# Keys and values of the second and third key unit in separate products, and a query high part made by two engines

## What was changed

Units 1 and 3 compute their keys alone where the whole unit was computed. Their values are computed after the last feed-forward product, before and after the first two query transposes, in place of seven products on zeros. ACT copies these values later too, those of unit 1 before it normalizes the last chunk and those of unit 3 behind the columns of the last chunk. Three equal high parts of the queries, written by one DVE instruction, become one copy on DVE and two on ACT. The first ten score maxima use a different order of PSUM banks, since bank 1 now holds values of unit 3.

```diff
+EARLY_BANKS = (2, 3, 2, 3, 2, 3, 1, 2, 3, 1)
-WARM_KEYS = (7, 3, 8, 8)
+WARM_KEYS = (3, 8, 8)
         def unit_tile(u, j):
-            return BU_BANK[:, j * D:(j + 1) * D] if is_q(u) else P67[:, j * BANK:(j + 1) * BANK]
+            return (BU_BANK if is_q(u) else P67)[:, j * D:(j + 1) * D] if u > 0 else P67[:, j * BANK:(j + 1) * BANK]
         def value_tile(u, j):
-            return P67[:, BANK + j * D:BANK + (j + 1) * D] if u == UNITS - 1 else unit_tile(u, j)[:, D:]
+            return (BU_BANK if u == OWN_AT + 2 else P67[:, BANK:])[:, j * D:(j + 1) * D] if u > 0 else unit_tile(u, j)[:, D:]
-                        bank = (2, 3, 1)[turn % 3] if i == 0 else ...
+                        bank = EARLY_BANKS[turn] if i == 0 else ...
             def qk_scale(u):
-                dve.wait_ge(v_copied, OT * keys_before(u if u == UNITS - 1 else u + 1))
+                dve.wait_ge(v_copied, OT)
             def qk_split(u):
+                elif is_q(u):
+                    st(v.tensor_copy(high[:, :, 0, :], rows_of(ra[:, z, :])))
             def k_columns(c):
+                if c == NCH - 1:
+                    act.wait_ge(values_ready, 1)
             def values_in(u):
-                if u == UNITS - 1:
-                    act.wait_ge(values_ready, 1)
+                if u > 0:
+                    act.wait_ge(values_ready, keys_before(u))
             def unit_in(u):
-                if not is_q(u):
+                if u == 0:
                     values_in(u)
             unit_in(3)
+            other_highs(2)
+            roots(3)
             mid_part(2)
-            roots(3)
             query_in(0, 0)
             query_in(0, 1)
+            values_in(1)
             apply_last_keys()
             k_columns(3)
+            values_in(3)
             other_highs(3)
             squares(4)
             def unit(u, tiles=range(OT)):
-                cols = slice(0, D) if is_q(u) else slice(D, 3 * D)
+                cols = slice(0, D) if is_q(u) else slice(D, 2 * D if u > 0 else 3 * D)
-            def last_unit(cols, at, done):
+            def values(u):
+                if u == UNITS - 1:
+                    pe.wait_ge(v_copied, OT * keys_before(u - 1))
+                elif u == OWN_AT + 2:
+                    pe.wait_ge(qn_done, u)
                 for j in range(OT):
                     for k in range(KD):
-                        ins = mm(P67[:, at + j * D:at + (j + 1) * D], ..., w_qkv[:, k, cols], ...)
+                        ins = mm(value_tile(u, j), ..., w_qkv[:, k, 2 * D:3 * D], ...)
+                ins.then_inc(values_ready, 1)
             early = STREAM[0]
+            values(1)
             query_T(0, 0)
             query_T(0, 1)
-            keep_warm(WARM_KEYS[0], BU_BANK)
+            values(3)
             stacked(pe, 0)
             stacked(pe, 1)
             pe.wait_ge(stk_act, OT)
             pe.wait_ge(gelu_done, HP * NCH)
             stream(early[0:2])
             norm_T("k", 3)
             stream(early[2:4])
             query_T(1, 0)
             stream(early[4:6])
-            last_unit(slice(D, 2 * D), 0, kv_ready)
+            unit(4)
+            pe.wait_ge(v_copied, OT * keys_before(4))
             stream(early[6:7])
-            last_unit(slice(2 * D, 3 * D), BANK, values_ready)
+            values(4)
```

More of the change, by code:

```diff
@@ L360, in unit_tile @@
         def unit_tile(u, j):
-            return BU_BANK[:, j * D:(j + 1) * D] if is_q(u) else P67[:, j * BANK:(j + 1) * BANK]
+            return (BU_BANK if is_q(u) else P67)[:, j * D:(j + 1) * D] if u > 0 else P67[:, j * BANK:(j + 1) * BANK]
         def unit_view(u):
-            return (BU_BANK if is_q(u) else P67[:, 0:BANK] if u == UNITS - 1 else P67[:, :]).rearrange("p (a n) -> p a n", a=OT)[:, :, 0:D]
+            return (BU_BANK if is_q(u) else P67[:, 0:BANK] if u > 0 else P67[:, :]).rearrange("p (a n) -> p a n", a=OT)[:, :, 0:D]
         def value_tile(u, j):
-            return P67[:, BANK + j * D:BANK + (j + 1) * D] if u == UNITS - 1 else unit_tile(u, j)[:, D:]
+            return (BU_BANK if u == OWN_AT + 2 else P67[:, BANK:])[:, j * D:(j + 1) * D] if u > 0 else unit_tile(u, j)[:, D:]
         def stack_banks(a):
@@ L457, in plan_stream @@
                     else:
-                        bank = (2, 3, 1)[turn % 3] if i == 0 else (6, 7, 4, 5)[turn % 4] if i == 1 else 6 + turn % 2 if kind == "max" or pos < last_max else 6
+                        bank = EARLY_BANKS[turn] if i == 0 else (6, 7, 4, 5)[turn % 4] if i == 1 else 6 + turn % 2 if kind == "max" or pos < last_max else 6
                         turn += 1
@@ L1805, in unit @@
                         pe.wait_ge(qn_done, u - 1 if is_q(u - 1) else u)
-                    reach(pe, v_copied, OT * keys_before(u))
-                cols = slice(0, D) if is_q(u) else slice(D, 3 * D)
+                    reach(pe, v_copied, OT if u > 0 else 0)
+                cols = slice(0, D) if is_q(u) else slice(D, 2 * D if u > 0 else 3 * D)
                 for j in tiles:
@@ L1814, in unit @@
                     ins.then_inc(kv_ready, 1)
-            def last_unit(cols, at, done):
[L1818 to L1821, removed]
+            def values(u):
[3 more added lines that the diff above has]
+                    pe.wait_ge(qn_done, u)
                 for j in range(OT):
                     for k in range(KD):
-                        ins = mm(P67[:, at + j * D:at + (j + 1) * D], u_k[chunk_of(u) % 2][:, k, j * P:(j + 1) * P], w_qkv[:, k, cols],
+                        ins = mm(value_tile(u, j), u_k[chunk_of(u) % 2][:, k, j * P:(j + 1) * P], w_qkv[:, k, 2 * D:3 * D],
                                  start=(k == 0), stop=(k == KD - 1))
-                ins.then_inc(done, 1)
+                ins.then_inc(values_ready, 1)
             def stack_half(u, a, e, bank):
@@ L1841, in stack_T @@
             def stack_T(a):
-                pe.wait_ge(parts_copied, 3)
+                pe.wait_ge(parts_copied, 4)
                 for e, ready in enumerate((stkT_act, stkT_dve)):
@@ L2025, in _ @@
             stream(early[4:6])
-            last_unit(slice(D, 2 * D), 0, kv_ready)
+            unit(4)
+            pe.wait_ge(v_copied, OT * keys_before(4))
             stream(early[6:7])
-            last_unit(slice(2 * D, 3 * D), BANK, values_ready)
+            values(4)
             query_T(1, 1)
             pe.wait_ge(x_upd, NCH)
-            keep_warm(WARM_KEYS[1], T_BANK)
+            keep_warm(WARM_KEYS[0], T_BANK)
             pe.wait_ge(qn_done, UNITS)
             stream(early[7:8])
+            keep_warm(WARM_KEYS[1], T_BANK)
+            pe.wait_ge(qsstep, SPLIT_STEPS * (UNITS - 1) + 1)
             keep_warm(WARM_KEYS[2], T_BANK)
-            pe.wait_ge(qsstep, SPLIT_STEPS * (UNITS - 1) + 1)
-            keep_warm(WARM_KEYS[3], T_BANK)
             stream(early[8:])
```

## The computation

```python
x = _L0_cond_ref(x, cond, ...)              # S5 scan block, then a GELU feed-forward, on all 1024 tokens
# _L1_cond_ref
x_mod = _rms(x) * (1.0 + scale_msa) + shift_msa
q, k, v = split(x_mod @ qkv_w, 3)           # D = 256, 16 heads of 16
q = rope(_rms(q, lnq_w)); k = rope(_rms(k, lnk_w))
attn = softmax(q @ k.T / sqrt(16)); x = x + gate_msa * (attn @ v @ proj_w + proj_b)
h = _rms(x) * (1.0 + scale_mlp) + shift_mlp
x = x + gate_mlp * ((silu(h @ w1_w) * (h @ w3_w)) @ w2_w)
```

## Baseline

| | before |
|---|---|
| median of 3 runs (lowest to highest), us | 214.8 (213.87 to 214.99) |
| the profiled execution: its own time / its span, us | 214.33 / 212.5 |
| spans of the 8 cores, us | 210.9 to 212.5 |
| granted clock of the cores | 0.998 to 1.0 |
| PE / DVE / ACT / POOL busy, us | 194.8 / 161.8 / 117.3 / 75.9 |
| chain that ended last | PE 45%, DVE 33%, issue 9%, POOL 7%, ACT 4% |

### Its profile

How to read it: one execution, slowest core, us unless ns; L and a number is a source line. 1 busy time by engine, 2 the same in 40 slices (tenths; PEclk the granted TensorE clock), 3 DMA queues, 4 the chain that set the end, 5 groups by cost and what they waited for, 6 DMA issues and landing times.

```text
span 212.5 us, 3767 instructions; the slowest of 8 cores (210.9 to 212.5 us)
## 1 busy us (share of the span) xinstructions
PE 194.8 (92%) x1378; PEld 132.7 (62%) x1378; DVE 161.8 (76%) x378; ACT 117.3 (55%) x195; POOL 75.9 (36%) x107
## 2 busy tenths in 40 slices
PE   8996898998899997999798997989999989999994
PEld 2455686877798797699584734443344434434993
DVE  4999989498846798888998898999989888215222
ACT  6065961538328627724895676065565676854120
POOL 5136101968998847207725535015000000001000
PEclk9999999999999999999999999999999999999999
DMA  4899994000000000073036064850000000000001
GB/s 85 268 309 342 308 263 165 5 0 0 2 5 0 0 3 0 0 140 61 0 73 126 5 122 75 211 200 0 1 3 0 0 3 1 3 0 2 3 0 49
DMA packets 19586, 15.04 MB, mean 71 GB/s; under 512 B 13488, under 2 KB 17008, under 8 KB 19568
## 3 DMA queue, kind: packets, MB, share of 16 engines
q1 hardware_dynamic: 19568, 14.80, 26.1%
HBM read 11.38 MB, written 0.26 MB: 55 GB/s over the span
## 4 chain that ended last, share of the span: by engine, by line
PE 45%; DVE 33%; issue 9%; POOL 7%; ACT 4%; POOLq 0%; DVEq 0%; ACTq 0%
PE P L2007 7%; DVE pmax L1247 6%; PE P L1995 6%; PE P L1952 5%; PE P L1700 5%; PE P L1782 3%; POOL nrm L607 3%; PE P L1794 3%; PE P L1754 3%; PE P L2118 2%; DVE h_lo L1054 2%; DVE bn L832 2%; POOL s_buf L716 2%; PE P L1690 2%; PE P L1811 2%
## 5 line engine op out<-in xcount | busy, mean ns | idle before, releaser
L1247 DVE TENSOR_REDUCE pmax<-P 128x1 f32<-128x512 f32 x64 | 41.7, 685 | 4.6 <-PE P L1952 4.4
L1655 ACT ACTIVATE s_buf<-P 128x1024 f32<-128x1024 f32 x32 | 32.7, 1024 | 16.1 <-PE P L1995 15.8
L1700 PE MATMUL P<-zeros_bf 128*128 128x512 bf16 x97 | 26.9, 410 | 1.3 <-DVE zeros_bf L928 1.0
L1952 PE MATMUL P<-work,q_st 96*128 96x512 bf16 x64 | 23.3, 384 | 3.1 <-DVE pmax L1247 1.3
L2007 PE MATMUL P<-s_buf,v_all 128*32 128x256 f32 x256 | 20.2, 391 | 0.1
L1472 ACT ACTIVATE s_buf<-P,small 128x256 f32<-128x256 f32 x32 | 13.4, 470 | 12.5 <-PE P L1767 5.2
L1995 PE MATMUL P<-q_st,work 98*128 98x256 bf16 x128 | 19.3, 273 | 0.0
L1794 PE MATMUL P<-w_hi,h_hi 128*128 128x256 f32 x64 | 19.2, 299 | 0.0
L1794 PE MATMUL P<-w_lo,h_hi 128*128 128x256 f32 x64 | 18.1, 283 | 0.0
L1794 PE MATMUL P<-w_hi,h_lo 128*128 128x256 f32 x64 | 18.1, 283 | 0.0
L1480 ACT ACTIVATE h_hi<-s_buf 128x512 fp32r<-128x512 f32 x16 | 9.8, 628 | 14.8 <-PE P L1794 14.6
(11 more groups left out here) (253 smaller groups left out, 438.2 us busy)
## 6 DMA issues: line engine op xcount, KB each, us to landing
v_all<-in_L_cond_W SPq DMA_DIRECT2D x2, 1024.0 KB, 16.1
work<-in_L_cond_adaln_w SPq DMA_DIRECT2D x1, 1536.0 KB, 21.2
s_buf<-in_L_cond_w_w SPq DMA_DIRECT2D x2, 640.0 KB, 8.3
work<-in_L_cond_Wm SPq DMA_DIRECT2D x1, 768.0 KB, 10.1
w_qkv<-in_L_cond_qkv_w SPq DMA_DIRECT2D x1, 768.0 KB, 14.0
s_buf<-in_L_cond_w_w SPq DMA_DIRECT2D x1, 704.0 KB, 5.9
x_tok<-in_x SPq DMA_DIRECT2D x2, 256.0 KB, 5.9
work<-in_L_cond_Wm SPq DMA_DIRECT2D x1, 512.0 KB, 6.2
```

The lines of the kernel that those rows point to most:

```text
L1247: v.tensor_reduce(out=pmax[:, m, hd, t, half:half + 1], in_=bank, axis=AX.X, op=ALU.max).then_inc(bank_used, 1)
L1655: a.activation(probs[:, b % (PV_LAG + 1), :], (P01, P23)[b % 2][:, :], ACT.Exp).then_inc(p_ready, 1)
L1700: mm(bank, zeros_bf[:, :], zeros_bf[:, :].unsqueeze(1).to_broadcast([P, BANK // P, P]), start=True, stop=True)
L1952: return mm(bank, q_st[0:SP_ROWS, h, t * P:(t + 1) * P], k_st[0:SP_ROWS, h, half * BANK:(half + 1) * BANK], start=True, stop=True)
```

## Measured

The edit cost 1.6% of the run time.

The changed kernel takes 218.06 us (median of 4 runs, 217.5 to 218.29) against 214.86 us before (213.87 to 214.99). The ratio is 1.0155, with a 95% interval of 1.0118 to 1.0193: slower by 3.2 to 3.3 us, beyond the range of 214.1 to 217.1 us that was forecast.

The account below looks back on a forecast made before the run. The prediction took a chain through DVE, POOL and ACT, with ACT last at the last chunk, as the bound. Delays of 0.65 + 0.5 us, less 0.1 us, gave 215.9 us, within 214.1 to 217.1 us.

Parts of the forecast that it names:

- TensorE is not the bound around the two key units: From 83 to 118 us the chain ending last avoids TensorE; 1.7 to 1.8 us saved per keys-only unit shorten waiting.
- About 0.7 us of the shorter DVE cast reach the statistics of the last chunk: A third of the 1.91 us cast stays, freeing 1.3 us; waiting for ACT's squares leaves some 0.7 us.
- ACT's added steps delay the normalization of the last chunk by 0.65 us: Two high parts, a root and late values on ACT move its start from 115.65 to near 116.3 us.
- Two banks for the first six maxima cost another 0.5 us: Early maxima alternate between two banks, so the keys of unit 4 wait for two more maxima: 0.5 us.
- The sum of 1.1 us: Delay up to the squares of unit 4: 0.65 + 0.5 us, less 0.1 us won earlier, about 1.1 us.
- What follows is serial: Behind the squares of unit 4, starting near 121.4 instead of 120.27 us, everything is serial; the kernel takes 215.9 us.

## Afterwards

### Why the prediction had the direction right and the size wrong

**The main cause.** The kernel is 3.2 us slower mainly because the last of the ten early score maxima now sits in PSUM bank 1, into which TensorE writes the second half of unit 4's transposes. DVE does that maximum only after it has copied the first half, so the second half comes 1.3 us later on every core, and the idle time in this wait drops TensorE to 1.2 GHz on some cores, about 1.2 us more on each of them. Swapping the last two banks back gave 215.66 instead of 218.06 us, 2.4 of the 3.2 us; the same swap alone in the kernel before made it 217.79 us, 1.0151 times its time. Six products on zeros in the wait, which leave the wait as it is, gave 216.9 us and no core at the lower clock there, so the clock's part is 0.9 us (by the ratios) to 1.2 us (by the medians). What is left, 1.0 us by the time of the swapped kernel beside the kernel before (ratio 1.0048) and 1.2 us by the traces, comes ahead of the squares of unit 4. There a third bank for the first six maxima brought 0.5 us back and the high parts back on DVE 0.6 to 0.7 us, each tried alone and seen in the traces; the kernel times of both (ratios 1.0032 and 1.0040) do not stand clear of 1.0048, and no run has both.

**TensorE is not the bound around the two key units, so shortening them gains nothing.** Right, as seen at unit 3. The keys of unit 3 took 1.99 us instead of 3.70 us, and from the normalization of its chunk to the squares of unit 3 the time stayed at 7.7 us. The saved time became idle time of PE: 2.29 us instead of 0.70 us ahead of the transposes of that chunk.

**About 0.7 us of the shorter DVE cast reach the statistics of the last chunk.** Missed, without a price, as ACT comes last there. The cast took 1.37 instead of 1.91 us, not 0.6 us. The 1.91 us was no measure of the work to divide by three: the same cast took 0.96 us where POOL was idle, and a third of it takes 0.42 us. The 0.54 us that were saved reached the sums of unit 3 and were lost again in a later addition on DVE, which took 1.30 us where it had taken 0.69 us. The statistics end 5.8 us after the squares of unit 3 in both kernels. Both DVE steps overlap a POOL subtraction.

**ACT's added steps delay the normalization of the last chunk by 0.65 us.** Right: 0.67 us. Its terms were a little off: the query middle part starts 0.8 us later instead of 0.7 us, and the copies of the transposed queries 0.8 us later instead of 0.6 us. With the high parts back on DVE the normalization returned to 7.0 us, and the squares of unit 4 came 0.6 to 0.7 us sooner. But the copy of unit 1's values, which the prediction put last in that sum, is worth less than it looked: moved behind the columns, it brought 0.2 us at the squares of unit 4 and no measurable time.

**Two banks for the first six maxima cost another 0.5 us.** Right: a third bank brought 0.5 us back at the squares of unit 4 (12.27 instead of 12.79 us after the squares of unit 3). The sum of 1.1 us up to that point was 1.2 us in the trace.

**"What follows is serial", so these 1.1 us are all, and the time is 215.9 us.** This is the step that failed. It took everything behind the squares of unit 4 as a chain that only shifts. The bank order was read for the first six maxima and not for the last four, although the diff showed the last maximum in bank 1 and the code shows PE waiting for the last maximum of that bank between the two halves of the transposes. The sum lacked a term of 1.3 us and, behind it, the clock's 0.9 to 1.2 us. With only this corrected the kernel took 215.66 us, 1.0 us more than the kernel before on the same chip (ratio 1.0048), close to the 1.1 us forecast for the whole.

### What to carry to other kernels

When a change reorders buffers, follow each buffer to its last use and to the instruction that waits for it, not only through the part where the reordering was needed: here two equal swaps, each of a single pair of banks, were worth 2.4 and 3.2 us. On TensorE a short new wait can cost twice its length (here 1.3 us of wait and 1.05 to 1.25 us of clock on some cores), because the idle time may bring the lower clock for the products behind it; filling the wait with products on zeros shows the clock's share in one run. A step taken off one engine is worth its time only if the engine that receives it is not the one that comes last there.

### What the runs showed of the hardware

**The lower clock comes on some cores and not on others, for the same gaps.** In the changed kernel one core has the same 1.38 and 1.09 us of idle time as the slowest one, and keeps its clock, its products 0.22 us apart:

```profile
131.44 1.09 PE L1846 MATMUL P<-ident_bf,s_buf 128*98 128x128 bf16 x16 [1.38 <-DVE pmax L1250]
133.62 0.38 PE L1960 MATMUL P<-work,q_st 96*128 96x512 bf16 x1 [1.09 <-DVE work L1203]
133.83 0.38 PE L1708 MATMUL P<-zeros_bf 128*128 128x512 bf16 x1
```

Three of eight cores fell there in the changed kernel, four of eight in the kernel before with the late bank alone, none with products on zeros in the wait. The Trainium skill, in "TensorE: Matmul & The Clock Gate", section "Wait — 56ns, not 53.3ns?", gives 426.7 ns at 1.2 GHz and 215.7 ns at 2.4 GHz from one 512-column product to the next; the trace agrees with 0.43 and 0.22 us.

**The lower clock costs nothing where PE has slack.** On four other cores of the changed kernel it fell to 1.2 GHz at about 100 us, after PE had stood idle for 2.3 us. On them, as on the others, the squares of unit 3 start 5.65 us after the columns of the chunk before, within 0.03 us, and the shift rows come at 32.2 us. The shortened unit made that idle time: no core of the kernel before fell there. So the mean clock of a core, 0.992 in most, does not tell whether it lost time.

**Some DVE steps stretch beside POOL.** In the changed kernel POOL's timeline has these two subtractions:

```profile
106.75 1.16 POOL L724 TENSOR_TENSOR s_buf<-s_buf 128x512 bf16<-128x512 f32 x1 [1.72 <-ACT s_buf L1553]
111.40 1.15 POOL L724 TENSOR_TENSOR s_buf<-s_buf 128x512 bf16<-128x512 f32 x1 [3.50 <-ACT s_buf L1553]
```

They end at 107.91 and 112.55 us, and each starts just ahead of a DVE step. The DVE cast from 106.81 us ended at 108.18 us, in 1.37 us where the same form took 0.42 us alone; the DVE addition from 111.80 us ended at 113.10 us, in 1.30 us where it took 0.69 us in a kernel whose subtraction had ended before it. The end of the POOL step plus the DVE step's own time is 108.3 and 113.2 us, so DVE looks as if it stood still until POOL was done. The cast of all three parts in the kernel before fits too: POOL's subtraction ended at 108.52 us, 0.96 us more is 109.48 us, and the cast ended at 109.34 us. Not every step is held. In the kernel before, POOL subtracted from 111.23 to 112.39 us, and a DVE product that reads PSUM kept its 0.69 us:

```profile
111.55 0.69 DVE L1133 TENSOR_TENSOR s_buf<-P,qrstd 128x512 f32<-128x512 f32 x1 [0.30 <-ACT qrstd L1535]
```

This is a reading of overlaps; no run took the POOL step away. The Trainium skill, in "SBUF — State Buffer", section "SBUF: two separate sides", says that a GpSimd instruction and a VectorE instruction with two inputs in SBUF, or in a mode that uses two ports, share a pair of ports as an exclusive lock, which whoever starts first holds for the whole instruction. The three steps above agree with that within 0.15 us.
